# Cross-attention in steps of a whole batch, with 64-row score products and the softmax's inverse sums applied to the outputs

### What is the reference?

```python
x = layernorm(x + linear_attention(x))
# cross-attention, 16 batches, 64 queries and 64 keys in each, 32 heads of width 8
q = rope((x @ Wq).reshape(b, n, 32, 8));  k, v = split(ctx @ Wkv);  k = rope(k)
w = softmax(einsum('bqhd,bkhd->bhqk', q, k) / sqrt(8))
x = layernorm(x + einsum('bhqk,bkhd->bqhd', w, v) @ Wout + bout)
# experts
h = rmsnorm(x) ; scores = softmax(h @ router_w.T) ; topk_w, topk_ids = top_k(scores, 4)
routed = sum over the 4 chosen experts of topk_w/sum * (silu(g) * u) @ w2[e]
shared = silu(h @ sg) * (h @ su) @ sd
out = layernorm(x + routed + shared)
```

### What does the change do?

A step of the attention is now a whole batch, with both groups of heads. The keys are copied 4 times and not 8, and a score product reads 64 rows of queries and keys (one half of the partitions) and 256 columns, so that a batch has four such products, two on each half of the rows. Its scores fill two PSUM banks. VectorE's maxima run over 1,024 columns, subtraction and sums over 768. The probabilities are transposed as they are, without the division; the inverse sums are spread by GpSimd into 256 columns, turned by one small product for each group into the free half of the output's bank, and VectorE multiplies the copied outputs by them. Scores run one step ahead of the transposes, which are one step behind the exponentials, and three buffers of 1,024 columns replace six of 512. Early intermediates move to another region; the late experts' weights are loaded four at a time as batches finish. The third pair of token tiles goes through norm and router beside attention, and 12 scatters are issued beside it, two in a step from step 12, where 8 were before.

```diff
-            for s in range(UNITS + PV_LAG):
-                if s < UNITS:
...
-                    ins = mm(ps(("S", s))[:, :].rearrange("p (r k) -> p r k", r=PAIRS), qpe[:, g, b].rearrange("p l s -> p (l s)"),
-                             kbd[:, g, :, b * S:(b + 1) * S], start=True, stop=True)
...
+            def scores(b):
...
+                for g in range(KC):
+                    for half in range(2):
+                        rows64, to = slice(64 * half, 64 * half + 64), at + 512 * half + QUAD * S * g
+                        ins = mm(banks[:, to:to + QUAD * S].rearrange("p (r k) -> p r k", r=QUAD),
+                                 qpe[rows64, g, b].rearrange("p l s -> p (l s)"), kbd[rows64, b, g],
+                                 start=True, stop=True)
...
+            def turned_inverse(b):
+                tile = b // BT
+                pe.wait_ge(inverse_ready, b + 1)
+                for g in range(KC):
+                    at = KC * P + g * P + (b % BT) * S
+                    ins = mm(ps(("O", tile))[:, at:at + S], inverse_of[b % 2][:, g, :], fold[:, :], start=True, stop=True)
...
+            for s in range(-1, LAST + 1):
+                for i in due("y", s):
+                    projected(i)
+                if 0 <= s - 1 < B:
+                    turned_probs(s - 1)
+                if s + 1 < B:
+                    scores(s + 1)
+                if 0 <= s - 2 < B:
+                    turned_inverse(s - 2)
+                for i in due("scored", s):
+                    scored(i)
+                if 0 <= s - 1 < B:
+                    values(s - 1)
...
-            for r in range(PAIRS):
-                v.tensor_scalar(kbd[:, KC - 1, r, :], kT[:, KC - 1, :], pairmask[:, r:r + 1], None, ALU.mult)
+            for r in range(QUAD):
+                spread_keys(KC - 1, r)
...
-            for u in range(UNITS):
-                if u < POOL_UNITS:
-                    pool.wait_ge(rinv_ready, u + 1)
-                    grid = probs[u % PROBS].rearrange("p (r k) -> p r k", r=PAIRS)
-                    g.tensor_tensor(grid, grid, sinv[:, u % PROBS, :].unsqueeze(2).to_broadcast([P, PAIRS, S]), ALU.mult)\
-                        .then_inc(probs_ready, 1)
-                for i in due("gains", u):
+            for s in range(LAST + 1):
+                for i in due("gains", s):
                     gains(i)
                     number_rows(i)
-                if u >= SEND_FROM:
-                    sort_rows(sent // TOP, (sent % TOP,))
-                    sent += 1
-            for n in range(sent, 2 * TOP * BESIDE):
-                if n == 2 * TOP * BESIDE - 1:
+                if s >= SEND_FROM:
+                    for _ in range(SEND_EACH):
+                        sort_rows(sent // TOP, (sent % TOP,))
+                        sent += 1
+                if 0 <= s - 1 < B:
+                    spread_inverse(s - 1)
+            for n in range(sent, TOP * TT):
+                if n == 2 * TOP * (PR - 2) + 2:
                     gains(PR - 1)
                     number_rows(PR - 1)
                 sort_rows(n // TOP, (n % TOP,))
-            for t in range(TT - 4, TT):
-                sort_rows(t)
...
-            sp.wait_ge(bank_full, FULL[("S", UNITS - 1)])
-            load_experts(EARLY, EARLY + LATE, ld_late)
-            sp.wait_ge(bank_full, FULL[("T", UNITS - 1)])
-            load_experts(EARLY + LATE, E, ld_late)
+            e = EARLY
+            while e < E:
+                end = min(e + LATE, E)
+                used = min(-(-(end - EARLY) * WE // BATCH), B)
+                sp.wait_ge(pv_done, KC * used)
+                load_experts(e, end, ld_late)
+                e = end
```

More of the change, by code:

```diff
@@ L54, in decoder_layer @@
     PR = TT // 2
-    ACT_SPREAD = KC
-    ACT_PAIRS = 2
-    UNITS = B * KC
+    QUAD = PAIRS // 2
+    SUMS = KC * PAIRS
+    DIRECT = 4
+    ACT_SPREAD = 2
     BLK = HG // 4
-    POOL_UNITS = UNITS - 2
     NT = (T * TOP + E * (P - 1)) // P
@@ L81, in decoder_layer @@
         sem = lambda name: stack.enter_context(nc.semaphore(name))
-        bank = [stack.enter_context(nc.psum_tensor(f"bank{i}", [P, 512], F32)) for i in range(BANKS)]
+        banks = stack.enter_context(nc.psum_tensor("bank", [P, BANKS * 512], F32))
+        bank = [banks[:, 512 * i:512 * (i + 1)] for i in range(BANKS)]
         WE = KC * GU + D
@@ L158, in decoder_layer @@
         pairmask = sb("pairmask", [P, PAIRS])
+        quadmask = sb("quadmask", [P, QUAD])
+        halfmask = sb("halfmask", [P, 2, HD])
+        fold = sb("fold", [P, S])
         headmask = sb("headmask", [P, HG])
         parmask = sb("parmask", [P, 2])
-        keep = sb("keep", [P, 512])
-        probs = [region_w[:, 512 * i:512 * i + 512] for i in range(4)] + [keep[:, :], r1(KC * PAIRS * T, 512)]
+        keep = region_q[:, 3584:4096]
+        probs = [region_w[:, 0:1024], region_w[:, 1024:2048], xa_in[:, :]]
         PROBS = len(probs)
+        inverse_of = [sb(f"inverse_of{i}", [P, KC, P]) for i in range(2)]
+        o_raw = sb("o_raw", [P, KC, P])
         fill = sb("fill", [P, ROW])
@@ L245, in decoder_layer @@
         final_mv, final_rstd, final_ready, stored = sem("final_mv"), sem("final_rstd"), sem("final_ready"), sem("stored")
-        GROUPS, BANK_OF = [], {}
+        GROUPS, BANK_OF, BANKS_OF = [], {}, {}
         DRAINS = {"A": [], "V": []}
         def group(key, reader=None, where=None):
-            BANK_OF[key] = where if where is not None else len(GROUPS) % BANKS
+            BANKS_OF[key] = where if isinstance(where, tuple) else (len(GROUPS) % BANKS if where is None else where,)
+            BANK_OF[key] = BANKS_OF[key][0]
             GROUPS.append(key)
@@ L279, in decoder_layer @@
             group(("qT", i), "A")
[L280 to L287, removed]
+        AT = dict(y=(7, 11, 15), add=(7, 11, 15), gains=(7, 11, 15), norm=(8, 12, 16), turned=(8, 12, 16),
+                  h_out=(9, 13, 17), scored=(9, 13, 17), route=(9, 13, 17), weigh=(10, 14), copies=(10, 14),
+                  ranked=(10, 14), place=(11, 15))
@@ L288, in due @@
         def due(name, s):
             return [i for i, at in enumerate(AT[name]) if at == s]
-        BESIDE = PR - 2
-        SEND_FROM = 24
-        idle_sum = lambda s: 6 + ((s - PV_LAG) // 4 + 1) % 2
-        for s in range(UNITS + PV_LAG):
-            if s < UNITS:
[L295 to L299, removed]
+        SEND_FROM = 12
@@ new lines, in decoder_layer, with multiplied @@
+        SEND_EACH = 2
+        LAST = B + 1
+        idle_sum = lambda s: 6 + (s - 4) // 2 % 2
+        def multiplied(s):
+            return (s - 4) // 2 if s >= 4 and s % 2 == 0 else None
+        for s in range(-1, LAST + 1):
+            for i in due("y", s):
+                group(("y", i), None, idle_sum(s))
+            if 0 <= s - 1 < B:
+                for g in range(KC):
+                    group(("T", s - 1, g), None, 4 + g)
+            if s + 1 < B:
+                at = 2 * ((s + 1) % 2)
+                group(("S", s + 1), None, (at, at + 1))
+            if s >= 3 and s % 2 == 1:
+                group(("O", (s - 3) // 2), None, 6 + (s - 3) // 2 % 2)
@@ L300, in decoder_layer @@
             for i in due("scored", s):
-                group(("r", i), None, (s + 1) % 3)
+                group(("r", i), None, idle_sum(s))
             for i in due("turned", s):
                 group(("hT", i), None, idle_sum(s))
[L304 to L308, removed]
-                DRAINS["A"].append(("S", s))
@@ L310, in decoder_layer @@
[L310 to L329, removed]
+            for i in due("ranked", s):
+                group(("rank", i), None, idle_sum(s))
+        for s in range(LAST + 1):
+            DRAINS["A"] += [("hT", i) for i in due("h_out", s)]
+            if 0 <= s - 1 < B:
+                DRAINS["A"] += [("T", s - 1, g) for g in range(KC)]
+            if s < B:
+                DRAINS["A"].append(("S", s))
+            DRAINS["V"] += [("rank", i) for i in due("place", s)]
+            if multiplied(s) is not None:
+                DRAINS["V"].append(("O", multiplied(s)))
+            DRAINS["V"] += [("y", i) for i in due("add", s)] + [("r", i) for i in due("route", s)]
@@ L330, in decoder_layer, with shared_group @@
+        def shared_group(name, n, where):
+            group((name, n), None, where)
+        shared_group("g", 0, 0)
+        group(("y", PR - 1), None, 4)
+        group(("rank", PR - 2), None, 6)
+        shared_group("u", 0, 1)
+        shared_group("g", 1, 2)
+        group(("hT", PR - 1), None, 5)
+        shared_group("u", 1, 3)
+        group(("r", PR - 1), None, 6)
+        shared_group("g", 2, 0)
+        shared_group("u", 2, 1)
+        group(("rank", PR - 1), None, 4)
         group(("total", 0), None, 5)
-        shared_group(2, ("u",)), shared_group(3)
+        shared_group("g", 3, 2)
@@ L332, in decoder_layer @@
+        shared_group("u", 3, 3)
         for i in range(PR):
-            group(("sd", i), None, (6, 7, 4, 5)[i])
```

(187 more changed lines are left out.)

174 lines of the change are left out of this document (65 added, 109 removed).

### What did one profiled run look like?

How to read it: one execution, slowest core, us unless ns; L and a number is a source line. 1 busy time by engine, 2 the same in 40 slices (tenths; PEclk the granted TensorE clock), 3 DMA queues, 4 the chain that set the end, 5 groups by cost and what they waited for, 6 DMA issues and landing times.

```text
span 321.0 us, 6381 instructions
## 1 busy us (share of the span) xinstructions
PE 270.3 (84%) x1759; PEld 195.9 (61%) x1760; DVE 219.0 (68%) x668; ACT 158.4 (49%) x502; POOL 171.9 (54%) x212
## 2 busy tenths in 40 slices
PE   4799998879999895979698599999999999990830
PEld 4654486725565563656246388888888888860620
DVE  1587498969989899896189236666666666660680
ACT  2412188688887864863240145555555555520040
POOL 8500004686556437777778116666665655662780
PEclk9999999999999999999799789999999999995785
DMA  8999990000000000299995515544444444302951
GB/s 228 331 348 285 195 173 7 0 0 3 0 4 2 2 0 16 63 358 329 279 329 206 146 41 144 153 134 130 134 130 116 139 137 116 82 0 95 354 166 43
DMA packets 41767, 43.48 MB, mean 135 GB/s; under 512 B 5475, under 2 KB 39567, under 8 KB 41744
## 3 DMA queue, kind: packets, MB, share of 16 engines
q1 hardware_dynamic: 37184, 34.75, 40.2%
q0 software_dynamic: 4560, 8.44, 7.9%
HBM read 29.47 MB, written 17.76 MB: 147 GB/s over the span
## 4 chain that ended last, share of the span: by engine, by line
PE 55%; DVE 18%; POOL 10%; issue 6%; DMA 5%; ACT 2%; SPq 1%; POOLq 0%; DVEq 0%
PE bank L707 18%; PE bank L721 9%; POOL sorted_rows L1322 8%; PE bank L604 6%; PE bank L694 4%; PE bank L497 4%; PE bank L615 2%; PE bank L545 2%; PE bank L714 2%; PE bank L634 2%; DVE negmax L953 2%; DMA region_q<-in_ctx_dram 2%; DVE ssum L956 2%; DVE big L860 2%; DVE res L1084 1%
## 5 line engine op out<-in xcount | busy, mean ns | idle before, releaser
L1355 POOL DMA_INDIRECT routed_rows<-region_w,dest x63 | 62.0, 984 | 51.9 <-issue 33.5
L707 PE MATMUL bank<-big,region_q 128*128 x252 | 66.5, 388 | 0.4 <-ACT region_q L1224 0.4
L707 PEld LDWEIGHTS bank<-big,region_q 128*128 128x128 f32 x252 | 48.7, 194 | 7.4 <-issue 0.8
L1224 ACT ACTIVATE region_q<-bank,nw 128x128 f32<-128x128 f32 x126 | 39.3, 364 | 14.3 <-PE bank L694 14.1
L1046 DVE TENSOR_TENSOR region_q<-bank,region_q 128x128 f32<-128x128 f32 x63 | 18.4, 291 | 38.3 <-ACT region_q L1228 38.3
L1228 ACT ACTIVATE region_q<-bank 128x128 f32<-128x128 f32 x63 | 17.5, 277 | 50.3 <-PE bank L707 50.3
L721 PE MATMUL bank<-big,region_q 128*128 x126 | 37.8, 382 | 0.0
L1322 POOL DMA_INDIRECT sorted_rows<-region_v,row_i x32 | 32.8, 1026 | 8.7 <-issue 8.7
L604 PE MATMUL bank<-big,region_q 128*128 128x512 f32 x64 | 35.4, 640 | 2.5 <-ACT region_w L1198 1.3
L1335 POOL TENSOR_TENSOR region_w<-region_w,sinv 128x512 f32<-128x512 f32 x20 | 20.9, 1043 | 19.9 <-DVE sinv L967 19.8
L1056 DVE TENSOR_SCALAR region_w<-bank,region_q 128x256 f32<-128x256 f32 x63 | 30.1, 477 | 0.0
(11 more groups left out here) (207 smaller groups left out, 540.9 us busy)
## 6 DMA issues: line engine op xcount, KB each, us to landing
big<-in_L_ffn_w_dram SPq DMA_DIRECT2D x6, 1408.0 KB, 19.4
region_q<-sorted_rows SPq DMA_DIRECT2D x63, 129.0 KB, 2.1
sorted_rows<-fill SPq DMA_DIRECT2D x1, 4128.0 KB, 32.6
big<-routed_rows SPq DMA_DIRECT2D x8, 512.0 KB, 7.3
big<-in_L_ffn_w_dram SPq DMA_DIRECT2D x3, 1280.0 KB, 12.5
res<-in_x_dram SPq DMA_DIRECT2D x2, 512.0 KB, 4.7
out_dram<-res SPq DMA_DIRECT2D x8, 128.0 KB, 2.1
routed_rows<-region_w,dest POOLq DMA_INDIRECT x63, 2.3
```

Source lines behind the costliest of these rows:

```text
L707: ins = mm(bank[2 + i % 2][:, 0:GU], xe_T[i % 2][:, c, :], big[:, c * GU:][:, bass.ds(at, GU)], start=(c == 0), stop=(c == KC - 1))
L1224: ins = a.activation(xe_T[i % 2][:, c, :], bank[i % 2][:, c * P:(c + 1) * P], ACT.Copy, scale=nw[:, c:c + 1])
L1355: g.indirect_dma_start(routed_rows[:, :], bass.IndirectOffsetOnAxis(ap=dest[:, i:i + 1], axis=0), y_e[i], None, bounds_check=last_row, oob ...
```

### How long did it take before?

| what | value |
|---|---|
| measured times, three runs | 324.13, 326.51, 327.04 us |
| profiled execution, first to last instruction | 321.0 us |
| TensorE busy | 270.3 us (84%) |
| VectorE busy | 219.0 us (68%) |
| ScalarE busy | 158.4 us (49%) |
| GpSimd busy | 171.9 us (54%) |
| first score product / last softmax multiply on GpSimd | 65.7 / 137.45 us |
| last scatter on GpSimd ends / first expert tile starts | 176.97 / 182.04 us |
| VectorE busy in 105 to 130 us | 23.33 of 25.00 us |
| GpSimd busy in 150 to 170 us | 15.58 of 20.00 us |
| TensorE busy in 200 to 290 us (experts) | 88.32 of 90.00 us |

### Did it help?

The edit cost 3.1% of the run time.

The change made the kernel slower. Three runs took 334.20, 334.41 and 334.55 us against a median of 326.46 us in four runs before. The recorded ratio is 1.031, with a 95% interval of 1.025 to 1.037. The profiled execution spans 332.6 us where the one before spanned 321.0.

The account below looks back on a forecast made before the run. The prediction had TensorE and VectorE alternately limiting attention, GpSimd's scatters holding back the experts, and TensorE bounding their loop. Gains of 4 us at the start and 6 to 7 behind attention, 10 to 12 in all, gave 315 us, 303 to 325.

Parts of the forecast that it names:

- The pace of attention: In attention, a batch was expected to take 4.4 to 4.6 us, with the end near 134 us; little won.
- ScalarE's new wait on the transposes: In every attention step ScalarE would newly wait on the transposes, its work staying near 3.5 us; no size given.
- The stage behind attention: From attention's end to the experts, 38 us were expected where 44.6 were, so experts start near 172.
- fewer scatters would be left: Behind attention GpSimd would have 20 scatters left instead of 24, worth 5 us.
- The gain at the start: Before attention, four fewer masked key copies there and four fewer later were to be worth about 4 us.
- The rival: Attention steps wait in turn for scores, exponentials, transposes, copies: 5.4 us a batch, 330 us; chance of slower 0.06.
- the other half of that rival: In attention, 64-row products would cost as much each as half a 128-row one does per column.
- 1.26 us for a scatter and its gap: Behind attention, one GpSimd scatter costs 1.03 us and a gap, together 1.26 us; four fewer give 5 us.
- The shared expert's products: Behind attention, shared products of about 30 us were to keep TensorE busy.
- its sum: Over the whole kernel, 4 us at the start and 6 to 7 behind attention, 10 to 12 in all.

### Why was the prediction wrong?

- **The pace of attention was mis-sized, and this is the main cause.** The prediction added up each engine's work in a batch and expected 4.4 to 4.6 us, attention ending near 134 us where it had ended at 137.45. It named ScalarE's new wait on the transposes but gave it no price. By its own marks, from the first score product to GpSimd's last piece of the softmax, attention took 71.8 us before, 4.5 us a batch, and 86.0 us after, 5.4 us a batch, ending at 151.0 us. In a step the transposes are of the very batch whose exponentials ScalarE has just ended, and ScalarE copies them out before it starts the next batch. So exponentials, transposes and copies run one after another in a circle of 3.8 us. That alone is the pace of the kernel before (3.75 us), and not the 3.3 us of TensorE's work; but nothing is left in reserve, so the work that is placed beside it, routing above all, goes into the circle: the last eight steps took 45.9 us for 40.8, and the second step, where the scores of the third batch stand on TensorE behind the transposes of the first, 6.3 us for 3.2. ScalarE waited 15.2 us for transposes, for 2.2 before. With the transposes moved one step later, and nothing else, the kernel went from 3.1% to 1.3% above the time before, and attention, from first maximum to last value product, from 84.6 back to 77.4 us, where 77.2 was the time before. In the opposite direction, the kernel before with one batch less of lag took 343.6 us for 324.6. The old units had five to six units of lag, two and a half batches and more; the step of a whole batch left one.
- **The granted clock was left out.** The prediction took TensorE's durations from stretches at 1.00. The new order leaves TensorE idle, 3.66 us before the first transposes, and these ran at a granted clock of 0.50: eight took 1.94 us, where eight at 1.00 take 1.06. A projection of two tiles, behind 1.45 us of idle time, took 3.34 us for 1.73. In the 40 us from 150 the clock was 0.81 where it had been 0.87, in 100 to 150 us 0.91 where it had been 1.00. Keeping TensorE busy with 110 transposes that nobody reads brought the kernel to 0.7% above the time before. In 145 to 155 us the clock was 0.65 without them and 1.00 with them; how the clock is set is not shown. Clock and circle overlap: filling the idle time gave 2.4% alone, and 1.1%, with 74 such transposes, once the transposes of the probabilities were a step later and the wait behind attention was gone.
- **The stage behind attention was expected to shrink by 6 to 7 us, from 44.6 to 38.** By the same marks it measured 42.9 us, 1.7 us less. Counted from the last value product, which stood 6.6 us behind that mark before and does so no longer, it even grew, from 38.0 to 43.2 us. It was right that fewer scatters would be left, but scatters were not all it waited for. GpSimd's fixed order put the last pair's inverse deviations behind two scatters that wait for the third pair's ranks, and TensorE stood still for 5.27 us. With these deviations two scatters earlier the idle time was 0.76 us, the experts began 5.6 us earlier, and the kernel was 1.7% above the time before and not 3.1%. The half clock slowed the shared expert's products in the same stretch: four took 3.76 us at 154.5 us and 1.88 us at 161.8.
- **The gain at the start was not there.** The masked key copies did stand on the chain of waits, with 5.4 us, and they left it. But TensorE's products of the linear attention ran only 0.5 us shorter beside them and took their place, so the first maximum came 0.6 us earlier for 4 us expected. The prediction took a piece off the chain without asking what ran beside it.
- **The rival was named but priced as an outsider.** Tight steps, each waiting in turn, were put down at 5.4 us a batch and 330 us, with a chance of 6% for slower. The measured pace was 5.4 us by the same marks. That this agrees is in part luck, as the other half of that rival did not happen: the 64-row products ran two at a time (from 84.54 us on they start in pairs, less than 0.01 us apart), eight instructions of 256 columns in 1.06 us where before four of 512 columns took 2.1 us a batch.
- **Two smaller figures of the prediction do not come out of its rows.** 1.26 us for a scatter and its gap is 0.96 + 0.30 us of a single one; the row of all 32 gives 1.03 + 0.27 = 1.30. The shared expert's products, "about 30 us", add up to 24.4 us in the rows before. Neither changes the forecast.
- **Part of what the forecast had as its sum exists, but not in this order of work.** With the transposes a step later, the deviations two scatters earlier and 74 transposes of the identity added, the same new attention takes 320.2 us, 1.4% under the time before (0.6 to 2.2%), and 72.7 us for 77.2 in attention; 10 to 12 us had been forecast, and 4 are there. Whether the kernel before would gain from such added transposes too was not tried. What remains open as well is how much the routing steps could still give: two of them take 8.7 and 9.1 us in the changed kernel, the latter with the output projection of one pair and the placement of another in the same step. Spreading these was not tried.

### What carries over to other kernels?

When a step is made larger, the lag between its stages has to be counted in time and in engine turns, not in steps: if an engine both feeds another one and reads back its result within the same step, the step costs the sum of the circle (3.8 us here) and not the work of the busiest engine (3.3 us). Add up that circle from the rows before adding up engines, and ask what happens to it when side work lands in it: that is where the time was lost here. Where TensorE is the one that waits, add what the lower clock then costs (5.1 us of attention here). A piece taken off the chain of waits is worth only the distance to whatever ran beside it. And an instruction in a fixed queue that waits for a late result should stand behind everything whose input is already there.

### What did the runs show of the hardware?

- Added work that nobody reads can raise TensorE's granted clock and pay for itself: 110 transposes of the identity in its idle times moved the clock in 145 to 155 us from 0.65 to 1.00 and took 2.4% of the time off.
- Products of 64 rows on the two halves of the partitions ran together: the four of a batch, 1,024 columns in all, took 1.06 us, and one 128-row product of 512 columns took 1.05 us.
- One batch of lag less cost the kernel before 19 us, 25 us in attention, where the waits now stand on TensorE, VectorE, ScalarE and GpSimd alike.
